# Runge-Kutta stage of a four-layer residual kernel: p sum on GpSimd, one square bank, the q1 term of the third sub-step mixed on VectorE

## The reference, cut to the layer that the change touches

`x` is 128 x 32 x 256. A GRU, two attention blocks and a network of coupled oscillators are each added to it in turn. The oscillators' layer is the last; it goes through 32 time steps, one after the other, each a fourth-order Runge-Kutta step of four sub-steps.

## Time and profile before

| what | value |
|---|---|
| time, median of 3 runs | 1986.27 us (1984.89 to 1988.27) |
| profiled execution, its own time | 1985.07 us |
| profiled execution, span | 1983.3 us |
| mean granted TensorE clock | 0.972 |
| PE busy | 1838.2 us, 93% |
| DVE (VectorE) busy | 1078.5 us, 54% |
| ACT (ScalarE) busy | 808.9 us, 41% |
| POOL (GpSimd) busy | 380.9 us, 19% |

### The profile page before, as it was taken

One profiled execution on the slowest core, in us unless ns is written; L12 is line 12 of the kernel. 1 busy time (PEld: TensorE's weight loads), 2 busy tenths in 40 slices (PEclk: granted clock), 3 DMA queues, 4 the chain that ended last, 5 costly groups with the idle time before them and its releaser, 6 DMA issues.

```text
span 1983.3 us, 37692 instructions
## 1 busy us (share of the span) xinstructions
PE 1838.2 (93%) x14471; PEld 1372.2 (69%) x14471; DVE 1078.5 (54%) x2639; ACT 808.9 (41%) x1827; POOL 380.9 (19%) x301
## 2 busy tenths in 40 slices
PE   6999799899999999999999999999999995699888
PEld 6999676477567747765775677477667742488887
DVE  3444322453635554564545555454635545699998
ACT  2444343244334334333443443253334321266666
POOL 0266300140013004000400210040004004022222
PEclk9999799899999999999999999999999997799999
DMA  9225133031111301310311112022102000000000
GB/s 336 94 95 222 43 129 128 1 128 65 65 65 64 128 1 65 128 64 2 128 65 64 65 73 120 1 82 112 65 16 113 2 9 0 1 17 17 17 17 23
DMA packets 22577, 140.40 MB, mean 71 GB/s; under 512 B 1964, under 2 KB 9864, under 8 KB 17800
## 3 DMA queue, kind: packets, MB, share of 16 engines
q1 hardware_dynamic: 22408, 138.07, 17.8%
HBM read 120.90 MB, written 17.17 MB: 70 GB/s over the span
## 4 chain that ended last, share of the span: by engine, by line
issue 50%; PE 31%; DVE 9%; POOL 8%; DMA 1%; ACT 1%; SPq 0%; POOLq 0%; DVEq 0%; ACTq 0%
PE bank L741 7%; POOL rstd L552 7%; PE bank L690 4%; PE bank L680 4%; PE bank L792 3%; PE bank L981 3%; PE bank L974 3%; DVE arena L1520 3%; DVE arena L1532 1%; PE bank L785 1%; PE bank L814 1%; POOL arena L597 1%; PE bank L751 1%; POOL arena L572 1%; DMA arena<-in_L_cond_ada_w 1%
## 5 line engine op out<-in xcount | busy, mean ns | idle before, releaser
L1051 ACT ACTIVATE arena<-bank,col 128x512 f32<-128x512 f32 x448 | 306.8, 687 | 468.8 <-PE bank L741 312.7
L741 PE MATMUL bank<-xm_high,w_ring 128*128 128x512 f32 x1024 | 332.3, 400 | 4.0 <-DVE xm_low L1393 4.0
L552 POOL TENSOR_TENSOR rstd<-spread,minus_half 128x4 f32<-128x4 f32 x24 | 24.3, 1011 | 1111.1 <-DVE spread L1326 955.3
L792 PE MATMUL bank<-arena,w_out 128*128 128x512 f32 x512 | 228.2, 598 | 0.0
L741 PEld LDWEIGHTS bank<-xm_high,w_ring 128*128 128x128 f32 x1024 | 193.3, 189 | 47.2 <-DVE xm_low L1393 4.4
L741 PE MATMUL bank<-xm_low,w_ring 128*128 128x512 f32 x512 | 200.3, 391 | 0.0
L552 POOL TENSOR_TENSOR rstd<-ss,minus_half 128x32 f32<-128x32 f32 x32 | 172.8, 5427 | 109.4 <-DVE ss L1399 109.4
L1370 DVE STREAM_TRANSPOSE arena<-arena 32x512 f32<-32x512 f32 x256 | 179.9, 703 | 8.6
L792 PEld LDWEIGHTS bank<-arena,w_out 128*128 128x128 f32 x512 | 94.6, 190 | 114.3 <-issue 111.3
L741 PE MATMUL bank<-w_ring,xm_high 128*128 128x512 f32 x512 | 161.4, 396 | 0.0
L1051 ACT ACTIVATE arena<-bank 128x512 f32<-128x512 f32 x176 | 104.0, 595 | 125.4 <-PE bank L741 78.6
(11 more groups left out here) (138 smaller groups left out, 2883.2 us busy)
## 6 DMA issues: line engine op xcount, KB each, us to landing
w_ring<-w_parts SPq DMA_DIRECT2D x32, 3072.0 KB, 10.9
w_parts<-arena SPq DMA_DIRECT2D x24, 512.0 KB, 2.6
arena<-in_L_cond_qkv_w SPq DMA_DIRECT2D x12, 512.0 KB, 10.6
arena<-in_x SPq DMA_DIRECT2D x4, 1024.0 KB, 8.3
out_x<-arena SPq DMA_DIRECT2D x32, 128.0 KB, 1.7
w_out<-in_L_cond_out_w SPq DMA_DIRECT2D x1, 2048.0 KB, 18.5
w_f<-in_L_cond_ffn_w SPq DMA_DIRECT2D x2, 1024.0 KB, 15.5
arena<-in_L_cond_ada_w SPq DMA_DIRECT2D x1, 1536.0 KB, 14.3
```

The lines of the kernel that those rows point to most:

```text
L552: pool.tensor_tensor(dst, src, minus_half[:, 0:n], ALU.pow).then_inc(dst_ready.sem, 1)
L741: last = mm(ps[:, :], narrow(c, n), wide(c, w), start=((c, n, w) == (0, 0, 0)), stop=((c, n, w) == last_pass))
L792: last = mm(y_bank[c][:, :], w_out[:, QUAD * q + h, c * P:(c + 1) * P], oT[:, h, :], start=(q == 0 and h == 0), stop=(q == QUADS - 1 and h ...
L1051: act.activation(dst, ps[:, 0:width], func, **kw).then_inc(ring.emptied_sem["act"], 1)
```

```diff
 # GpSimd, net_step
-                pool.wait_ge(z_ready3.sem, z_ready3.at(t, 2))
-                pool.tensor_tensor(net["p_sum"], net["p_scaled"], net["q_scaled"], ALU.add)...
-                pool.wait_ge(z_ready3.sem, z_ready3.at(t, 4))
+                pool.wait_ge(z_ready3.sem, z_ready3.at(t, 1))
                 if before is not None:
                     sum_out(before)
+                pool.tensor_tensor(net["p_sum"], net["p_scaled"], net["q_scaled0"], ALU.add)...
+                for k in (1, 2):
+                    pool.wait_ge(q_scaled_ready.sem, q_scaled_ready.at(t, k + 1))
+                    pool.wait_ge(p_sum_ready.sem, p_sum_ready.at(t, k))
+                    pool.tensor_tensor(net["p_sum"], net["p_sum"], net[f"q_scaled{k}"], ALU.add)...
 # TensorE, net_step
+                pe.wait_ge(q_ready.sem, q_ready.at(t, C))
+                add_tile(odd, q0_ident, q_of[0], True)
                 pe.wait_ge(w0_ready.sem, w0_ready.at(t, 1))
                 add_tile(even, ident[:, :], net["w0"], True)
                 couple(t, 0, even)
                 pe.wait_ge(y1_ready.sem, y1_ready.at(t, 1))
-                add_tile(odd, ident[:, :], net["y1"], True)
-                add_tile(odd, q0_ident, q_of[0], False)
+                add_tile(odd, ident[:, :], net["y1"], False)
                 couple(t, 1, odd)
-                pe.wait_ge(y2_ready.sem, y2_ready.at(t, 2))
+                pe.wait_ge(y2_ready.sem, y2_ready.at(t, 3))
                 add_tile(even, ident[:, :], net["y2"], True)
-                add_tile(even, q1_ident, q_of[1], False)
                 couple(t, 2, even)
 # ScalarE, net_step
-                    for c in range(C):
-                        act.activation(sq_bank[c][:, 0:B], q_of[i][:, c, :], ACT.Square, ...)
-                    if i == 0:
-                        scaled(t, q_of[0], "q_scaled", P_NEXT["q0"], ...)
+                    act.activation(sq_bank[:, 0:C * B], q_of[i].rearrange("p c b -> p (c b)"), ACT.Square, ...)
+                    if i < 3:
+                        scaled(t, q_of[i], f"q_scaled{i}", P_NEXT[f"q{i}"], ...)
 # VectorE, net_step
-                mix(z, p0, EXTRA[3]["p0"], x_now, z_ready3)
-                cubed(t, 0, 0)
-                cubed(t, 0, 1)
-                raised(t, 0, 0)
-                raised(t, 0, 1)
+                cubed(t, 0)
+                raised(t, 0)
                 dve.wait_ge(y2_ready.sem, y2_ready.at(t, 1))
                 mix(net["y2"], q_of[0], EXTRA[2]["q0"], net["y2"], y2_ready)
-                mix(z, q_of[0], EXTRA[3]["q0"], z, z_ready3)
-                cubed(t, 1, 0)
-                cubed(t, 1, 1)
-                raised(t, 1, 0)
-                raised(t, 1, 1)
-                mix(z, q_of[1], EXTRA[3]["q1"], z, z_ready3)
-                mix(p_sum, q_of[1], P_NEXT["q1"], p_sum, p_sum_ready)
+                mix(z_sum, p0, EXTRA[3]["p0"], x_now, z_ready3)
+                cubed(t, 1)
+                raised(t, 1)
+                dve.wait_ge(q_ready.sem, q_ready.at(t, 2 * C))
+                dve.wait_ge(y2_ready.sem, y2_ready.at(t, 2))
+                mix(net["y2"], q_of[1], EXTRA[2]["q1"], net["y2"], y2_ready)
+                mix(z_sum, q_of[0], EXTRA[3]["q0"], z_sum, z_ready3)
+                mix(z_sum, q_of[1], EXTRA[3]["q1"], z_sum, z_ready3)
+                cubed(t, 2)
+                raised(t, 2)
                 dve.wait_ge(q_ready.sem, q_ready.at(t, 3 * C))
                 dve.wait_ge(z_ready3.sem, z_ready3.at(t, 3))
-                mix(z, q_of[2], EXTRA[3]["q2"], z, z_ready3)
-                cubed(t, 2, 0)
-                cubed(t, 2, 1)
-                raised(t, 2, 0)
-                raised(t, 2, 1)
-                mix(p_sum, q_of[2], P_NEXT["q2"], p_sum, p_sum_ready)
+                mix(z, q_of[2], EXTRA[3]["q2"], z_sum, z_ready3)
                 dve.wait_ge(q_ready.sem, q_ready.at(t, 4 * C))
                 dve.wait_ge(p_sum_ready.sem, p_sum_ready.at(t, 3))
                 mix(net["p_raw"], q_of[3], P_NEXT["q3"], p_sum, p_raw_ready)
-                cubed(t, 3, 0)
+                cubed(t, 3)
                 dve.tensor_scalar(p0, net["p_raw"], CLAMP - P_SHIFT, -CLAMP - P_SHIFT, ALU.min, ALU.max)...
-                cubed(t, 3, 1)
-                for c in range(C):
-                    raised(t, 3, c)
+                raised(t, 3)
+                for c in range(C):
                     clip_q(t, c)
```

More of the change, by code:

```diff
@@ L315, in build @@
         q_of = [view(f"q{i}", 256 * i, 256).rearrange("p (c b) -> p c b", c=C) for i in range(4)]
-        names = ("drive0", "drive1", "tanh", "v", "p0", "p_raw", "w0", "y1", "y2", "z", "p_scaled", "q_scaled", "p_sum", "outT")
+        names = ("drive0", "drive1", "tanh", "v", "p0", "p_raw", "w0", "y1", "y2", "z", "p_scaled", "q_scaled0", "p_sum", "outT", "q_scaled1", "q_scaled2")
         net = {n: view(n, 1024 + 256 * k, 256).rearrange("p (c b) -> p c b", c=C) for k, n in enumerate(names)}
         drive_of = (net["drive0"], net["drive1"])
-        q0_ident, q1_ident = view("q0_ident", 7424, P), view("q1_ident", 7552, P)
+        q0_ident = view("q0_ident", 7424, P)
+        assert 1024 + 256 * len(names) <= 7424
         out_rows = view("out_rows", 8192, 256)
-        sq_bank, raw_bank = (bank[6], bank[7]), bank[5]
+        sq_bank, raw_bank, z_bank = bank[6], bank[5], bank[7]
         o2T = sb("o2T", [P, C, P])
@@ L378, in build @@
         drive_ready, consts3, shift_ready = sem("drive_ready", C), sem("consts3"), sem("shift_ready")
[L379 to L382, removed]
+        tanh_ready, coupled, q_ready = (sem(n, 4 * C) for n in ("tanh_ready", "coupled", "q_ready"))
+        sq_ready3, v_ready, q_raw_ready = sem("sq_ready3", 4), sem("v_ready", 4), sem("q_raw_ready", C)
+        p_ready, p_raw_ready, p_scaled_ready, q_scaled_ready = (sem(n, k) for n, k in (("p_ready", 1), ("p_raw_ready", 1), ("p_scaled_ready", 1), ("q_scaled_ready", 3)))
+        w0_ready, y1_ready, y2_ready, z_ready3 = (sem(n, k) for n, k in (("w0_ready", 1), ("y1_ready", 1), ("y2_ready", 3), ("z_ready3", 4)))
         p_sum_ready = sem("p_sum_ready", 3)
@@ L599, in net_step @@
             def net_step(t, par, before, ahead):
-                pool.wait_ge(q_scaled_ready.sem, q_scaled_ready.at(t, 1))
-                pool.wait_ge(p_scaled_ready.sem, p_scaled_ready.at(t, 1))
-                pool.wait_ge(z_ready3.sem, z_ready3.at(t, 2))
-                pool.tensor_tensor(net["p_sum"], net["p_scaled"], net["q_scaled"], ALU.add).then_inc(p_sum_ready.sem, 1)
-                pool.wait_ge(z_ready3.sem, z_ready3.at(t, 4))
+                pool.wait_ge(z_ready3.sem, z_ready3.at(t, 1))
                 if before is not None:
                     sum_out(before)
+                pool.wait_ge(p_scaled_ready.sem, p_scaled_ready.at(t, 1))
+                pool.wait_ge(q_scaled_ready.sem, q_scaled_ready.at(t, 1))
+                pool.tensor_tensor(net["p_sum"], net["p_scaled"], net["q_scaled0"], ALU.add).then_inc(p_sum_ready.sem, 1)
+                for k in (1, 2):
+                    pool.wait_ge(q_scaled_ready.sem, q_scaled_ready.at(t, k + 1))
+                    pool.wait_ge(p_sum_ready.sem, p_sum_ready.at(t, k))
+                    pool.tensor_tensor(net["p_sum"], net["p_sum"], net[f"q_scaled{k}"], ALU.add).then_inc(p_sum_ready.sem, 1)
                 if ahead is not None:
@@ L1002, in net_step @@
                 couple(t, 3, odd)
-            pe.wait_ge(consts3.sem, 2)
+            pe.wait_ge(consts3.sem, 1)
             pe.wait_ge(kept_in.sem, 16)
@@ L1200, in net_step @@
                         act.activation(net["tanh"][:, c, :], q_of[i][:, c, :], ACT.Tanh).then_inc(tanh_ready.sem, 1)
-                    for c in range(C):
-                        act.activation(sq_bank[c][:, 0:B], q_of[i][:, c, :], ACT.Square, scale=(STEP[i] / 3) ** 0.5).then_inc(sq_ready3.sem, 1)
-                    if i == 0:
-                        scaled(t, q_of[0], "q_scaled", P_NEXT["q0"], q_scaled_ready, (q_ready.sem, q_ready.at(t, C)))
-                        if before is not None:
-                            send_out(before)
+                    act.activation(sq_bank[:, 0:C * B], q_of[i].rearrange("p c b -> p (c b)"), ACT.Square, scale=(STEP[i] / 3) ** 0.5).then_inc(sq_ready3.sem, 1)
+                    if i < 3:
+                        scaled(t, q_of[i], f"q_scaled{i}", P_NEXT[f"q{i}"], q_scaled_ready, (q_ready.sem, q_ready.at(t, C * i + C)))
+                    if i == 0 and before is not None:
+                        send_out(before)
                     if i == 1 and ahead is not None:
@@ L1212, in _ @@
             act.activation(q0_ident, ident[:, :], ACT.Copy, scale=EXTRA[1]["q0"]).then_inc(consts3.sem, 1)
-            act.activation(q1_ident, ident[:, :], ACT.Copy, scale=EXTRA[2]["q1"]).then_inc(consts3.sem, 1)
             drive(0, 0)
@@ L1520, in mix, with cubed, raised @@
                 dve.scalar_tensor_tensor(dst, src, coef, other, ALU.mult, ALU.add).then_inc(done.sem, 1)
```

(43 more changed lines are left out.)

## The result

The kernel after took 2041.18 us (2040.17 to 2043.02), beside 1986.97 us of the kernel before (now the median of four executions): a ratio of 1.0275 with a 95% interval of 1.0257 to 1.0293. It is 54.2 us slower, 1.69 us in each of the 32 steps. The profiled execution took 2043.02 us, its span is 2041.3 us, and the mean granted clock is 0.972, as before.

What follows compares the result with a forecast made beforehand. VectorE, 95% busy, looked like the limit, with TensorE, ScalarE and cross-engine order about as tight. Waits of 0.4 + 0.35 + 0.3 = 1.05 us, 1.0 after the clip, over 32 steps add 32 us: 2018 us, range 1998 to 2036.

Steps and rivals of the forecast that it cites:

- the wait of y2 for the q1 mix: Between q2 and q3: y2 waits for a mix behind raised(1), then its add; couple(2) 0.5 us later, q3 0.4 us later.
- the q0 product at the start of a step: Start of a step: q0 add waits for both clipped chunks ahead of w0, delaying couple(0) 0.25 to 0.5 us; 0.3 net.
- VectorE loses 0.6 us of work in a step: VectorE in each step: ten mixes become nine, four halved cubes merge; 0.6 us saved, which becomes idle time.
- The other side that the prediction named: Whole step: VectorE's stream is the whole limit, new waits fit its gaps; 0.6 us less, 1967 us; chance faster 0.09.
- z waits for its q2 mix: After q3: z's mix and add, 0.85 us, precede couple(3), formerly held 0.3 us by tanh; 0.5 more, partly hidden, 0.35 net.
- the add saved later: At the q0 product: an add saved later in the step, deducted from the 0.25 to 0.5 us delay of couple(0).
- A smoother clip returns a little: Clip in each step: a smoother clip gives back a little, taking the added 1.05 us to 1.0 us.

## Why the prediction was wrong

The direction and the main mechanism, waiting, held; the size did not. 2018 us with a range of 1998 to 2036 was forecast, 2041.18 was measured, 54 us more than before instead of 31. Two terms of the sum were too small: the wait of y2 for the q1 mix, put at 0.4 us in a step, was 0.96, and the q0 product at the start of a step, put at 0.3 us, was 0.63 to 0.68. The main cause of the loss: three pieces of work (the q1 mix into y2, z's mix with q2, the product of q0) stand where the next sub-step's product waits for them, with VectorE and TensorE idle meanwhile. With only these three moved, and no instruction removed, the kernel took 1996.09 us, 45.1 of the 54.2 us back.

- **VectorE loses 0.6 us of work in a step, and this becomes idle time: the idle time is there, the saving is not.** VectorE was busy 47.44 of 50 us before and 38.65 after, but over the whole layer its busy time was 236.91 us before and 238.34 after, with 912 instructions before and 756 after: fewer, and on average longer. With GpSimd's first p sum held back it was 223.64 us, 13 us less than before, or 0.4 us in a step. Its idle time in the layer rose by 57 us, which is the waiting and not a saving. The other side that the prediction named, a time of 1967 us set by VectorE's stream alone, would have needed the saving and a full VectorE. ScalarE, said to stand close behind, was busy 33.10 of 50 us before.
- **y2 waits for the q1 mix, priced at 0.4 us in a step: right in kind, and the term that was mis-sized most.** From q2 complete to q3 complete the step went from 1.78 to 2.74 us, 0.96 more. Two parts were missed. First, the mix was priced as the mixes of before, at some 0.4 us; it takes 0.79, because GpSimd's first p sum runs from 1885.12 to 1885.84 beside it and both read tiles in SBUF. With that sum made to wait until the mix is over the mix took 0.42 us and the kernel 2030.94 us, 10.2 us less. Second, the stretch from q2 to q3 that it was read against (2.03 us, 1896.11 to 1898.14) was an irregular one: the second `raised` came late there, and regular steps have 1.78 us. Against the regular one the prediction would have been 0.65 rather than 0.4, and with the 0.37 us of the longer mix 1.02, near the 0.96. A smaller miss is the y2 add: `couple(2)` started 0.55 us behind its start (1886.18 to 1886.73), not 0.45. Moving the mix ahead of one `cubed` and `raised` gave 26.7 us, putting the term back on TensorE 27.3 us: the same. It was the place of the mix and not its engine; the meeting with GpSimd's sum is a part of what this place cost.
- **z waits for its q2 mix, 0.35 us net: nearly right.** The stretch from q3 to the next q0 grew by 0.25 us; with z's mix alone moved ahead the kernel took 2028.27 us, 0.40 us less in a step.
- **The q0 product ahead of w0, 0.3 us net: half of what it cost.** From q0 to q1 the step grew by 0.68 us, and with the product alone put back the kernel took 2020.95 us, 0.63 us less in a step. The gross size named, 0.25 to 0.5 us, was low, and the deduction for "the add saved later" was wrong: behind `couple(0)` that add runs mostly while TensorE would wait for tanh(q1) anyway. The kernel after shows this wait, 0.32 us of idle time of TensorE's weight loads ahead of `couple(1)`, and the saved add bought next to nothing: q1 to q2 took 1.73 us where it had taken 1.76. In these lines L1536 is `raised`, which completes q1, L984 the product in `couple`, L1204 tanh:

```profile
1883.20 0.49 DVE L1536 SCALAR_TENSOR_TENSOR arena<-bank,arena 128x128 f32<-128x128 f32 x2 [0.91 <-PE bank L984]
...
1883.89 0.97 PEld L984 LDWEIGHTS bank<-arena 128*128 128x128 f32 x8 [0.32 <-ACT arena L1204]
```

- **A smoother clip returns a little: not shown.** The two `raised` and two `clip_q` that end a step took 0.88 us after (1890.06 to 1890.94) and 1.14 before (1883.55 to 1884.69), but this lies inside a stretch that grew, and it was not tried alone. With the three moves made, the stretch from q3 to the next q0 took 2.16 us where it had taken 2.53.

The added scalings, sums and merged instructions are not cleared entirely: about 10 us stay with the three moves made, and how they divide is open.

## What to carry to other kernels

In a chain of dependent steps, price a moved instruction by where its result is first waited for, and not by whether its engine has room: the same mix made this kernel 26.7 us slower behind `cubed` and `raised` than ahead of them. Count a saved instruction only if its engine is not waiting at that place. Read the base of each term from several steps, and look at what GpSimd does beside a VectorE instruction with two SBUF inputs.

## What the runs showed of the hardware

VectorE and GpSimd hold each other up here where a VectorE instruction has both inputs in SBUF (`arena` in the lines) and GpSimd reads SBUF too, and which of the two is lengthened depends on which started first. A VectorE mix with two SBUF inputs that started at 1885.34, behind a GpSimd sum of 1885.12 to 1885.84, took 0.79 us and ended 0.29 us after that sum. Where the mix started first (1888.50 to 1888.92, with the q1 mix moved ahead of `cubed`), GpSimd's addition took 0.84 us instead of 0.72. The wait is not idle time in the profile: it is inside the instruction's own duration. It shows in the mean of the group, here the mixes of the kernel after and then of the one with GpSimd's sums later, from 1740 to 1980 us (L1522 and L1523 are both the line of `mix`):

```profile
L1522 DVE SCALAR_TENSOR_TENSOR arena<-arena 128x256 f32<-128x256 f32 x124 | 59.0, 492 | 0.0
L1522 DVE SCALAR_TENSOR_TENSOR bank<-arena,bank 128x256 f32<-128x256 f32 x50 | 21.1, 422 | 0.9
```

```profile
L1523 DVE SCALAR_TENSOR_TENSOR arena<-arena 128x256 f32<-128x256 f32 x128 | 52.2, 423 | 19.0 <-POOL arena L612 19.0
```

492 ns against 423 for the form with both inputs in SBUF. The form that reads one input from PSUM has 422 ns in the kernel after, though GpSimd's sums ran beside it from 1885.99 on. The Trainium skill, page "SBUF — State Buffer", section "Who interferes with whom", says that a VectorE instruction with two SBUF inputs contends with a GpSimd instruction that reads SBUF, that one with at most one SBUF input, outside the two-port modes, does not, and that issue order decides which of them blocks; the traces here agree on all three.

TensorE's first pass after idle time is the longer one, here 0.38 us (at 1886.18) where the median pass is 0.28 us, at a granted clock of 1.00: eight passes of `couple` take 1.16 us where TensorE had waited (at 1883.89 in the kernel after, behind tanh) and 1.06 us where it ran on (1886.73). By this estimate each new wait in the order cost about 0.1 us beyond itself.
